# More dummy products ahead of the first layer in an eight-core graph network

## The chip, the cores and the metric

The kernel runs on the 8 cores of one Trainium2 chip. Each core has its own sixteen graphs and all the weights, and the cores don't talk to each other. The metric is the device time in microseconds of the slowest core. A profile is that of one execution, shown for its slowest core unless another is named.

## What is computed

Four graph layers, each inside `x = layernorm(x + layer(x, adj))`, on 128 graphs of 128 nodes with 256 features in float32:

```python
# layer 0: three graph convolutions
h = relu(adj @ (x @ W1) + b1); h = relu(adj @ (h @ W2) + b2); out = adj @ (h @ W3) + b3
# layer 1: hypergraph convolution 256 -> 512, relu, layer norm, hypergraph convolution 512 -> 256
# layer 2: attention scores masked by adj, softmax over the nodes, times v
# layer 3: attention-weighted hops, H = sum_k T^k x Wk + bk, relu
```

## The kernel before

Each core takes its sixteen graphs as eight pairs `p`. The work of a pair is cut into named steps on each engine: `ax` is adj times x, `h1` is that times W1, `s2` is the next layer's product with W2, `k` is a product for layer 1. The order of the steps of all pairs is written out by hand in one table for each engine (`PE_PLAN` and so on). `in_order` sorts a table by its numbers, and the engine issues the steps in that order; the numbers have no other meaning. TensorE begins with `setup_b1`, `setup_bk`, `setup_b3_b2` (biases spread over all partitions by products of one or three rows, lines 583 and 603), then `ax` of pair 0 (line 565), `h1` of pair 0, `ax` of pairs 1 and 2, `k` of pair 0 (line 677), `s2` of pair 0, `h1` of pair 1.

Large products are made from halves: `mm3` issues three products in fp32r, high by high, high by low and low by high (lines 550 to 552). `h1` and `s2` are four such triples, twelve records of 256 columns. `ax` uses plain float32 products, each of which stands as two records in the trace. After `ax`, ScalarE copies the bank to `axT_hi` and VectorE makes `axT_lo`, for which `h1` waits. After `h1`, ScalarE makes `h1T_raw` and `h1T_hi`, and VectorE `h1T_lo`, for which `s2` waits.

Eight PSUM banks are handed out in turn by `take`, which waits until the earlier user of the bank has been read; in the first eight turns there is nothing to wait for. Ahead of the table TensorE waits for the identity matrix and issues the dummy products, which nobody reads (`WARM_UP`, line 796). The DMA loads are issued by SyncE in their own order, and the bias rows by ScalarE's queue.

Of the kernel before, what the change touches and what calls it, by code (L numbers as in the profile page):

```python
# [20 lines left out]
F32R = mybir.dt.float32r  # L21

CORES = 8
WARM_UP = 3
P = 128
G = 2
EPS = 1e-5
# [211 lines left out]
def after(eng, signal, pair, k=None):  # L239

    if pair >= 0:
        eng.wait_ge(signal.of(pair), signal.at(pair, k))


def graph_block_kernel(nc, x, adjT, weights, out):
# [16 lines left out]
    def in_order(plan):  # L262

        steps = [(t, name, None) for name, t in plan.items() if name.startswith("setup")]
        steps += [(t[p], name, p) for name, t in plan.items() if not name.startswith("setup")
                  for p in range(PAIRS) if t[p] is not None]
        return [(name, p) for _, name, p in sorted(steps, key=lambda s: s[0])]

    with ExitStack() as ctx:  # L269
        def sb(name, shape, dtype=F32):  # L270
            return ctx.enter_context(nc.sbuf_tensor(name, shape, dtype))
# [20 lines left out]
        ident = sb("ident", [P, P])  # L292
# [238 lines left out]
        def _(pe):  # L531
            mm, turn = nc.tensor.matmul, nc.tensor.transpose
            ALL = slice(None)

            def take(step, p, k=0):

                turn_at = bank_turn[step, p][k]
                if turn_at >= len(banks):
                    held, held_p = takes[turn_at - len(banks)]
                    if held_p is None:  # L540
                        pe.wait_ge(*setup_read[held])
                    else:
                        after(pe, read[held][0], held_p, read[held][1])
                return banks[turn_at % len(banks)]

            def part(pair, *at):
                return pair[0][at], pair[1][at]

            def mm3(dst, lhsT, rhs, start, stop):
                mm(dst, lhsT[0], rhs[0], start=start, stop=False)  # L550
                mm(dst, lhsT[0], rhs[1], start=False, stop=False)  # L551
                return mm(dst, lhsT[1], rhs[0], start=False, stop=stop)  # L552
# [15 lines left out]
            def weigh(dst, srcT, w):  # L568
                for g in range(G):
                    for c in range(FC):  # L570
                        last = mm3(dst[:, g * F:(g + 1) * F], part(srcT, ALL, c, g, ALL), part(w, ALL, c, ALL),
                                   start=(c == 0), stop=(c == FC - 1))
                return last

            def rows_by(dst, srcT, w, g):
                for c in range(FC):
                    last = mm3(dst, part(srcT, ALL, c, g, ALL), part(w, ALL, c, ALL), start=(c == 0), stop=(c == FC - 1))
                return last
# [54 lines left out]

            def h1(p):
                bank = take("h1", p)
                pe.wait_ge(*lo_made["w1"])
                after(pe, ax_lo, p)
                for h in range(FC):
                    for c in range(FC):
                        last = mm3(bank[:, h * G * N:(h + 1) * G * N], part(w1, ALL, c, slice(h * P, (h + 1) * P)),  # L640
                                   part(axT[p], ALL, c, ALL, ALL), start=(c == 0), stop=(c == FC - 1))
                last.then_inc(h1_ps.sem, 1)
# [136 lines left out]
            def hop2_(p):  # L779
# [5 lines left out]
            steps = {  # L785
                "setup_b3_b2": b3_b2, "setup_b1": b1, "setup_bk": bk, "setup_w2_sums": w2_sums, "setup_wa": wa,
                "ax": ax, "h1": h1, "s2": s2_, "as2": as2, "s3": s3_, "gcn": gcn, "k": k, "kx": kx,
                "x2T": x2T_, "ak": ak, "score": score_row, "prob": prob_sum,
                "x3T": x3T_, "s_row": s_row, "hop1": hop1_, "hop2": hop2_,
# [4 lines left out]

            for _ in range(WARM_UP):
                mm(banks[-1][:, 0:P], ident[:], ident[:], start=True, stop=True)
# [8 lines left out]
        def _(act):  # L805
# [11 lines left out]
            def w2c_hi(_):  # L817
                act.wait_ge(mean_off, HC)
                copy(flat(w2c[0]), flat(raw["w2c"])).then_inc(hi_made["w2c"][0], 1)

            def hops_hi(_):
                act.wait_ge(*const_in["w_hop0"])
                for c in range(FC):
                    copy(w_hop01[0][:, c, :], w_hop_raw[c][:, 0:2, :].rearrange("p k n -> p (k n)"))
                    last = copy(w_s_hop2[0][:, c, 2:2 + F], w_hop_raw[c][:, 2, :])
                last.then_inc(hi_made["w_hop"][0], 1)
# [599 lines left out]
```

## Time and profile before

| | us |
|---|---|
| median of 3 runs (lowest, highest) | 240.04 (239.77, 240.5) |
| profiled execution | 239.75 |
| its span, slowest core (core 1) | 238.0 |
| spans of the eight cores | 235.5 to 238.0 |
| TensorE busy, share of the span | 220.6, 93% |
| VectorE, ScalarE, GpSimd busy | 176.0, 143.7, 114.1 |

The time is that of the whole execution, the span goes from the first to the last instruction of a core. A TensorE record's end is modelled, so records overlap; the distance between the starts of two records is what a product takes of the array. The granted clock is a share of 2.4 GHz, so that 0.50 is 1.2 GHz.

### The profile page before, as it was taken

To read this page: it belongs to the slowest core of one execution; us is meant where nothing else is said; L and a number is where in the kernel's file an instruction comes from. 1 tells how busy PE (TensorE), PEld (TensorE's weight loads), DVE (VectorE), ACT (ScalarE), POOL (GpSimd) and SP (SyncE) were. 2 spreads that over 40 slices of the span, in tenths; PEclk is the share of its full clock that TensorE was granted. 3 is DMA by queue.
4 is the path that set the end of the run, shared out by engine and by line. 5 is a ranking of instruction groups with operands and counts; after the bars stand their busy time and mean duration, and the time that the engine had idled before them with its cause. 6 is when DMAs were issued, how large, how long until landed. Compare 5 with 4: busy or idle time off the path is not lost. (4 is left out here: it accounts for less than half of the span.)

```text
span 238.0 us, 4864 instructions; the slowest of 8 cores (235.5 to 238.0 us)
## 1 busy us (share of the span) xinstructions
PE 220.6 (93%) x1472; PEld 202.5 (85%) x1472; DVE 176.0 (74%) x592; ACT 143.7 (60%) x311; POOL 114.1 (48%) x153
## 2 busy tenths in 40 slices
PE   4979999995999999999999999999999999999850
PEld 3678999995999998999899999898999989888740
DVE  0145366839685788988888889987899867994883
ACT  2164788555568835657465727756465776787714
POOL 1015268549259263885555124437085343525542
PEclk9999999999799999999999999999999999999997
DMA  5992224201000000000000000000000100111013
GB/s 118 314 295 93 66 61 55 66 3 44 22 1 3 0 1 3 1 3 0 1 3 0 0 3 1 0 0 4 1 4 0 44 3 9 36 44 47 1 45 132
DMA packets 8441, 9.11 MB, mean 38 GB/s; under 512 B 856, under 2 KB 7263, under 8 KB 8416
## 3 DMA queue, kind: packets, MB, share of 16 engines
q1 hardware_dynamic: 8404, 8.80, 12.7%
q8 instruction: 12, 0.20, 0.4%
q14 instruction: 13, 0.11, 0.2%
q10 hardware_dynamic: 12, 0.01, 0.0%
HBM read 6.70 MB, written 2.10 MB: 37 GB/s over the span
## 5 line engine op out<-in xcount | busy, mean ns | idle before, releaser
L1334 POOL TENSOR_TENSOR ln_rstd<-ln_var_eps,neg_half 128x2 f32<-128x2 f32 x32 | 22.8, 712 | 36.3 <-DVE ln_var_eps L1031 35.9
L851 ACT ACTIVATE x<-x,ln_shift,ln_rstd 128x256 f32<-128x256 f32 x48 | 26.1, 593 | 7.7 <-POOL ln_shift L1338 7.5
L550 PE MATMUL bank<-w2c_hi,hT_hi 128*128 128x256 f32 x64 | 19.0, 297 | 0.0
L551 PE MATMUL bank<-w2c_lo,hT_hi 128*128 128x256 f32 x64 | 18.0, 281 | 0.0
L552 PE MATMUL bank<-w2c_hi,hT_lo 128*128 128x256 f32 x64 | 18.0, 281 | 0.0
L1021 DVE BATCH_NORM_STATS2 ln_stats<-x 128x6 f32<-128x256 f32 x48 | 17.7, 411 | 0.0
L1360 POOL TENSOR_TENSOR y<-y,bk_sum 128x512 f32<-128x512 f32 x8 | 10.3, 1285 | 14.3 <-ACT y L811 14.3
L1317 POOL TENSOR_TENSOR incT_w<-incT,edge_inv 128x256 f32<-128x256 f32 x8 | 5.8, 722 | 22.5 <-DVE edge_inv L1091 22.5
L1346 POOL TENSOR_TENSOR x<-x,b_b_rows 128x512 f32<-128x512 f32 x8 | 10.3, 1285 | 8.6 <-DVE x L1187 5.5
L1123 DVE SCALAR_TENSOR_TENSOR h_act<-bank,deg_inv,hyp_b_row 128x512 f32<-128x512 f32 x16 | 11.9, 743 | 3.2 <-issue 2.2
L550 PE MATMUL bank<-w_hop_hi,x3T_hi 128*128 128x512 f32 x32 | 14.0, 436 | 0.0
L550 PE MATMUL bank<-hyp_w1T_hi,kxT_hi 128*128 128x512 f32 x32 | 13.4, 417 | 0.0
L1042 DVE TENSOR_TENSOR axT_lo<-bank,axT_hi 128x512 fp32r<-128x512 f32 x8 | 5.5, 687 | 10.2 <-ACT axT_hi L811 10.2
L551 PE MATMUL bank<-w_hop_lo,x3T_hi 128*128 128x512 f32 x32 | 12.7, 395 | 0.0
L551 PE MATMUL bank<-hyp_w1T_lo,kxT_hi 128*128 128x512 f32 x32 | 12.6, 395 | 0.0
L552 PE MATMUL bank<-hyp_w1T_hi,kxT_lo 128*128 128x512 f32 x32 | 12.6, 395 | 0.0
L552 PE MATMUL bank<-w_hop_hi,x3T_lo 128*128 128x512 f32 x32 | 12.6, 395 | 0.0
L811 ACT ACTIVATE y<-bank 128x512 f32<-128x512 f32 x16 | 9.5, 591 | 5.0 <-PE bank L552 4.8
L905 ACT ACTIVATE h_act<-h_act 128x512 f32<-128x512 f32 x16 | 10.0, 624 | 3.9 <-DVE h_act L1123 3.9
L1334 POOL TENSOR_TENSOR lnh_rstd<-lnh_var_eps,neg_half 128x2 f32<-128x2 f32 x8 | 5.5, 693 | 13.9 <-DVE lnh_var_eps L1031 13.9
L550 PEld LDWEIGHTS bank<-w2c_hi,hT_hi 128*128 128x128 f32 x64 | 12.1, 189 | 0.1
L551 PEld LDWEIGHTS bank<-w2c_lo,hT_hi 128*128 128x128 f32 x64 | 12.1, 189 | 0.1
(181 smaller groups left out, 838.9 us busy)
## 6 DMA issues: line engine op xcount, KB each, us to landing
x_in<-in_x SPq DMA_DIRECT2D x8, 256.0 KB, 4.1
out<-y SPq DMA_DIRECT2D x8, 256.0 KB, 2.2
adjT<-in_adjT SPq DMA_DIRECT2D x8, 128.0 KB, 2.4
x<-in_w SPq DMA_DIRECT2D x3, 256.0 KB, 5.9
qkv<-in_w_hop SPq DMA_DIRECT2D x2, 384.0 KB, 9.5
h_act<-in_hyp_w1T SPq DMA_DIRECT2D x1, 512.0 KB, 8.9
y<-in_hyp_w2T SPq DMA_DIRECT2D x1, 512.0 KB, 9.9
w_qkv_raw<-in_w_qkv SPq DMA_DIRECT2D x1, 384.0 KB, 11.6
```

The source lines that it names most:

```text
L550: mm(dst, lhsT[0], rhs[0], start=start, stop=False)
L551: mm(dst, lhsT[0], rhs[1], start=False, stop=False)
L552: return mm(dst, lhsT[1], rhs[0], start=False, stop=stop)
L811: return nc.scalar.activation(dst, src, ACT.Copy)
L851: nc.scalar.activation(buf[p][:, g, :], buf[p][:, g, :], ACT.Identity, bias=shift[n][p][:, g:g + 1], scale=rstd[n][p][:, g:g + 1]).then_in ...
L905: nc.scalar.activation(h_act[p][:, g, :], h_act[p][:, g, :], ACT.Relu).then_inc(relu_sb.sem, 1)
L1021: v.bn_stats(stats[n][p][:, g, :], src).then_inc(stated[n].sem, 1)
L1123: v.scalar_tensor_tensor(h_act[p][:, g, :], bank_of(f"widen{g}", p)[:, 0:DH], deg_inv[p][:, g:g + 1], hyp_b1_row[:], ALU.mult, ALU.add).th ...
L1317: gp.tensor_tensor(incT_w[p][:, :, 0:N], incT[p][:], edge_inv[p][:].unsqueeze(2).broadcast_to([P, G, N]), ALU.mult).then_inc(inc_w_made.se ...
L1334: gp.tensor_tensor(rstd[n][p][:], var_eps[n][p][:], neg_half[:], ALU.pow).then_inc(rooted[n].sem, 1)
L1346: gp.tensor_tensor(x2[p][:], x1[p][:], both(hyp_b2_row), ALU.add).then_inc(xx_half.sem, 1)
L1360: gp.tensor_tensor(y[p][:], y01[p][:, :, 0:F], both(bk_sum[:]), ALU.add).then_inc(y0_made.sem, 1)
```

## The change

`WARM_UP` goes from three to eight. A table `FILLS` and a function `keep_busy` are new; `h1` calls it between its `take` and its waits, and only for pair 0 does it issue anything: six products of the identity with itself into the bank that `h1` is about to overwrite. The results are not read.

```diff
-WARM_UP = 3
+WARM_UP = 8
+FILLS = {("h1", 0): 6}
...
+            def keep_busy(bank, step, p):
+
+                for _ in range(FILLS.get((step, p), 0)):
+                    mm(bank[:, 0:P], ident[:], ident[:], start=True, stop=True)
...
             def h1(p):
                 bank = take("h1", p)
+                keep_busy(bank, "h1", p)
                 pe.wait_ge(*lo_made["w1"])
                 after(pe, ax_lo, p)
```

## Rows read from the trace of the kernel before

**Rows 1.** Span and mean granted clock of three cores.

```profile
core 1: 238.0 us, clock 0.985
core 2: 236.4 us, clock 0.985
...
core 5: 235.5 us, clock 0.992
```

**Rows 2.** Timeline of core 1: start us, length us, engine, line, records, idle before.

```profile
1.53 1.65 PE L796 MATMUL bank<-ident 128*128 128x128 f32 x6 [1.53 <-POOL ident L1274]
5.09 2.04 PE L583 MATMUL bank<-rows,ones 1*128 1x512 f32 x2 [1.92 <-DMA rows<-in_hyp_b]
...
9.62 2.08 PE L565 MATMUL bank<-adjT,x_in 128*128 128x128 f32 x8
13.20 0.55 PE L550 MATMUL bank<-axT_hi,w_hi 128*128 128x256 f32 x1 [1.50 <-DVE axT_lo L1042]
...
15.90 3.60 PE L565 MATMUL bank<-adjT,x_in 128*128 128x128 f32 x16
19.31 0.64 PE L677 MATMUL bank<-incT_w,incT 128*128 128x129 f32 x4
19.70 0.36 PE L550 MATMUL bank<-w_hi,h1T_hi 128*128 128x256 f32 x1
19.90 0.28 PE L551 MATMUL bank<-w_lo,h1T_hi 128*128 128x256 f32 x1
20.02 0.28 PE L552 MATMUL bank<-w_hi,h1T_lo 128*128 128x256 f32 x1
...
59.54 0.71 PE L677 MATMUL bank<-incT_w,incT 128*128 128x129 f32 x4 [2.59 <-DVE axT_lo L1042]
```

**Rows 3.** Stretches of core 1: length, TensorE busy, then granted clock, DMA share, GB/s.

```profile
5.09:11.50 6.41, 6.41 (x16) 1.00 0.99 312
19.31:56.90 37.59, 37.59 (x303) 1.00 0.20 48
60.00:64.00 4.00, 4.00 (x22) 0.57 0.01 5
```

**Rows 4.** The same on core 5: TensorE's timeline, and one stretch.

```profile
13.23 0.55 PE L550 MATMUL bank<-axT_hi,w_hi 128*128 128x256 f32 x1 [1.50 <-DVE axT_lo L1042]
...
15.93 2.23 PE L565 MATMUL bank<-adjT,x_in 128*128 128x128 f32 x16
18.00 0.61 PE L677 MATMUL bank<-incT_w,incT 128*128 128x129 f32 x4
18.61 0.36 PE L550 MATMUL bank<-w_hi,h1T_hi 128*128 128x256 f32 x1
...
56.00:62.00 6.00, 3.52 (x28) 3.39 (x29) 5.44 (x10) 2.78 (x6) 2.25 (x3) 1.00 0.26 66
```

**Rows 5.** TensorE's timeline on core 2.

```profile
3.87 2.04 PE L583 MATMUL bank<-rows,ones 1*128 1x512 f32 x2 [0.69 <-DMA rows<-in_hyp_b]
...
11.97 0.55 PE L550 MATMUL bank<-axT_hi,w_hi 128*128 128x256 f32 x1 [1.50 <-DVE axT_lo L1042]
14.68 3.34 PE L565 MATMUL bank<-adjT,x_in 128*128 128x128 f32 x16
17.86 0.61 PE L677 MATMUL bank<-incT_w,incT 128*128 128x129 f32 x4
18.22 0.36 PE L550 MATMUL bank<-w_hi,h1T_hi 128*128 128x256 f32 x1
```

**Rows 6.** ScalarE and VectorE between h1 and s2 of pair 0, core 1.

```profile
16.20 0.84 ACT L863 ACTIVATE h1T_raw<-bank,vec_cols 128x256 f32<-128x256 f32 x2 [1.77 <-PE bank L552]
...
17.74 0.69 DVE L1042 TENSOR_TENSOR h1T_lo<-h1T_raw,h1T_hi 128x512 fp32r<-128x512 f32 x1 [2.25 <-ACT h1T_hi L811]
```

**Rows 7.** Load of x of pair 2: its issue (start, length), then median us to landing.

```profile
5.14 1.15 SPq L482 DMA_DIRECT2D x_in<-in_x  x1
x_in<-in_x SPq DMA_DIRECT2D x1, 256.0 KB, 8.6
```

## The prediction

> **What bounds the kernel now.** I read the cores' spans first, then TensorE's timeline of the opening, its busy time and granted clock in the stretches after it, and the same rows on two faster cores. Core 1 is the slowest at 238.0 us and the execution took 239.75, so 1.75 us lies outside the span; the median of the three runs, 240.04, is 0.29 above that [rows 1]. TensorE is the engine that never rests: from 19.31 to 56.90 it is busy for all of the 37.59 us on core 1, and its first idle stretch is the 2.59 us that end at 59.54, where the product on `incT` comes up behind VectorE's `axT_lo` [rows 2, 3]. So a product that starts later or earlier at 19.7 moves what follows by as much. Three cores show how exactly: from the first product of s2 of pair 0 (19.70, 18.22 and 18.61 us) to the end of the span it is 218.3 us on core 1, 218.2 on core 2 and 216.9 on core 5 [rows 1, 2, 4, 5]. I take that product as the milestone, and the sum is made there.
>
> Core 5 is 1.3 us shorter behind the milestone. Its granted clock is 1.00 from 56 to 62 us, where core 1's is 0.57 on the mean of 60 to 64 [rows 3, 4]. With levels 0.5 and 1 that is 4 x 0.43 / 0.5 = 3.4 us at 1.2 GHz, right behind the idle stretch, and core 1 pays 1.3 us for it.
>
> **The clock at the start.** The column of the granted clock reads 1.00 from 5.09 us on [rows 3], and the spacing of the products says otherwise. The sixteen records of `ax` from 15.90 to 19.31 on core 1 lie 3.41/16 = 0.213 us apart [rows 2], and core 5 runs most of the same ones (below) at half that: so 0.213 is the 1.2 GHz level and 0.11 the 2.4 GHz one. The first triple of `s2` on core 1 has its products 0.12 apart from 19.90 on [rows 2], so the rise came just before, at about 19.35. The engine had worked without idle from 13.20 until then: a lag of 6.15 us. On core 5 work began at 13.23; its sixteen took 18.00 - 15.93 = 2.07 us, which is three at 0.213 and thirteen at 0.11, so the rise came at 16.6, a lag of 3.3 us [rows 4]. What sets the place between 3.3 and 6.15 no row shows, so each core keeps its own lag in my sum. The work from 5.09 to 11.5 on core 1 was 6.4 us without idle too, and no rise came of it: the first 4.5 us of it are products with one or three rows of weights (`rows` and its like) [rows 2, 3]. I therefore count a stretch only from the first 128-row product, the `ax` at 9.62.
>
> **Part 1, five more dummies at first.** A dummy makes two records, so the three are x6, the eight x16. Six took 1.65 us of which the last 0.42; its start was 2.76, ten more at 0.213 put the sixteenth at 4.89 and the array is free at 5.10 [rows 2]. The next product (`rows`, b1) waited for its DMA until 5.09 on core 1: the cost there is 0.01 us. On core 2 it started at 3.87 [rows 5], so 1.23 us of delay lie bare there. But core 2 ends 1.6 us ahead of core 1 [rows 1], so this is paid out of slack. If the cover were gone on core 1 too, that is, if its DMA came at 3.87, the same 1.23 us would show, from below it can't be less than 0.
>
> **Part 2, six fills ahead of the first layer's product.** `take` has no wait in this turn, so the twelve records follow `ax` of pair 0 at once. That one runs to 11.70 by its modelled end, and the next can start 0.19 sooner, as 15.90 + 3.60 against 19.31 shows: 11.51. At the 1.2 GHz spacing the fills take 12 x 0.213 = 2.56 us and end at 14.07; `h1` now starts at 13.20, when `axT_lo` is there [rows 2]. So the idle 1.50 us hide most of it and 0.87 us stand out. If the clock were already up they would take 1.28 and end at 12.8, at no cost. The bounds are 0 and 0.87 and I take 0.87, since the rise is later than 14.07 on core 1 (below). No other engine issues or waits for anything new. Behind the fills in TensorE's queue stand `h1`, `ax` of pairs 1 and 2, `k` and `s2`.
>
> **Part 3, what the fills bring.** The stretch of 128-row work without idle begins at 9.62 instead of 13.20, 3.58 us earlier. With core 1's lag of 6.15 the rise is at 15.77 instead of 19.35. `h1` takes 15.90 - 13.20 = 2.70 us at the low clock [rows 2], so it would end at 16.77; the 1.00 us of it behind the rise takes half, so it ends at 16.27. Before it was 15.90: the first layer's product itself comes later by 0.37. The gain lies behind it. Sixteen `ax` and four `k` records, 15.90 to 19.70 = 3.80 us before, take about 2.1 us at the high clock. Then another thing is last: `s2` waits for the chain through ScalarE (`h1T_raw` from 16.20) and VectorE (`h1T_lo` 17.74, 0.69 long) [rows 6], which these engines take just as long for. Core 5, whose clock rose early, shows its length: from 15.93 to 18.61 = 2.68 us [rows 4]. So `s2` starts at 16.27 + 2.68 = 18.95 instead of 19.70: 0.75 us earlier. `ax` of pair 2 would start at about 17.2; its load, issued at 5.14 and 8.6 us on its way, is there by 13.8, or by 14.9 if the count begins at the issue's end [rows 2, 7], so DMA does not stop it.
>
> **The sum.** +0.01 +0.37 and then -1.13 between the end of `h1` and `s2` (2.68 for 3.80): -0.75. The fall of the clock behind the idle stretch near 57 us stays, since the stretch comes from VectorE and not from the start. 239.75 - 0.75 = 239.0 against the profiled execution; with the 0.29 to the median, 239.3. Other cores may gain less (core 2 loses: its sixteen took 17.86 - 14.68 = 3.18 us, fourteen of them at 0.213, so its rise was at 17.6, a lag of 5.6 [rows 5]; with `ax` at 9.63 its `h1` ends near 16.0 and `s2` starts at 18.7 instead of 18.22), but 18.7 still lies ahead of 18.95.
>
> The Trainium skill, page "TensorE: Matmul & The Clock Gate", Part 1, says that the array is throttled by default, that sustained activity releases it, and that the warm-up is a matter of time and not of the number of products. By that rule alone the eight dummies, which run straight into the setup products, would make one stretch from 1.53 on. The 6.4 us without a rise speak against it here; what it would give is rival 3.
>
> **Rival 1, the slowest cores also lose the fall near 57 us** (chance 0.15). Core 5 had about the same idle stretch and no fall, so it can be missed. It is worth 1.3 us on a core: 239.3 - 1.3 = 238.0 if every slow core misses it, but the slowest counts, and of the three cores shown here one did, so 238.0 to 239.1.
>
> **Rival 2, the fills do not help the clock, and only their 0.87 us remain** (0.14; this is the one on the slow side). The mechanism is products on the identity, nearly all zeros, which no row shows ahead of a rise: the sixteen `ax` records that stand ahead of it on core 1 have the same shape but real data. If the rise stays at 19.35, the 0.87 us pushed past it are run at double rate: +0.43, 240.5. If it is pushed along with the start of `h1` (14.07 + 6.15 = 20.2), it is +0.87, 240.9. It decides as soon as the rise on the slow cores comes later than about 18.4: all at 0.213 the 20 records behind `h1` end at 16.77 + 4.26 = 21.03, and half of what lies behind the rise comes off, so (18.4 + 21.03) / 2 = 19.7, today's start of `s2`.
>
> **Rival 3, the eight dummies lift the clock on every core** (0.05). Then the setup's 4.53 us take 2.27, `ax` starts at 7.37, `h1` about 2.65 later (0.95 for `ax`, 1.70 for the chain), ends at 11.5; `ax` of pair 2 waits for its load at 13.8, and `s2` starts near 15.1: -4.6, 235.4. The dummies' stretch, 3.57 us, is longer than core 5's lag but shorter than core 1's, so it may come on single cores; the slowest sets the time.
>
> **Rival 4, nothing to measure** (0.16): the slowest core is one whose setup DMA comes late, or whose lag is long whatever is put ahead, and the gain of 0.75 shrinks to 0.3 or less: 239.7 to 240.1.
>
> My own case has 0.50, with its own range 238.9 to 239.7.
>
> **How the numbers follow.** About 0.3% (0.72 us) is what a measurement here can tell from no change, so faster begins below 239.32. My case lies on that line: 0.25 on each side. Faster: 0.25 + 0.15 + 0.05 = 0.45. Same: 0.25 + 0.16 + 0.06 from rival 2's cheaper price = 0.47. Slower: 0.08. The range leaves out rival 3, the lower part of rival 1 and the dearer price of rival 2: 238.3 to 240.5.
>
> **What would show it.** Part 1: b1 at 5.1 us on every core. Part 2: twelve records from 11.5 on, no idle ahead of `h1`, `h1` at about 14.1 on the slow cores. Part 3: spacing falls from 0.213 to 0.12 us between 12.9 and 15.8; `s2` of pair 0 between 18.0 and 19.0. Pass-through: 218.3 us from there to the end where the clock falls near 57 us, 216.9 where it doesn't. I am wrong if the spacing is still 0.213 beyond 16 us, if it is already 0.11 in the setup products, if a new idle stretch appears between 19 and 56 us, or if the idle stretch near 57 changes its length.

## The result

The change makes the kernel faster: 238.73 us (median of 20 runs, 237.82 to 240.41) against 240.14 of before (20 runs). The ratio is 0.9946 with a 95% interval of 0.9931 to 0.9961. The profiled execution took 238.72 us, its slowest core 236.7 of span against 238.0. The ratios here and below leave out runs in which a whole die, or a part of one, was at a lower granted clock: two of the twenty of before (265.7 and 265.8 us), for instance, and twelve of fourteen of the first kernel with fills near 57 us (257.7 to 261.4 us).

The spans of the changed kernel fall into two groups. Before, the eight lay between 235.5 and 238.0 us without such a gap.

```profile
core 0: 236.5 us, clock 0.985
core 1: 234.0 us, clock 0.977
core 2: 234.3 us, clock 0.971
core 3: 236.4 us, clock 0.984
core 4: 233.8 us, clock 0.977
core 5: 236.7 us, clock 0.985
core 6: 234.1 us, clock 0.978
core 7: 236.2 us, clock 0.985
```

The fast cores 1, 2, 4 and 6 have the lower mean clock. To see why, here is TensorE's timeline of core 5, the slowest (start, length, engine, line, records); line 803 is the dummies, line 550 the fills, lines 589 and 609 the setup products, line 571 `ax`, line 556 the high by high products, line 684 `k`.

```profile
1.53 3.78 PE L803 MATMUL bank<-ident 128*128 128x128 f32 x16 [1.53 <-POOL ident L1281]
5.24 2.07 PE L589 MATMUL bank<-rows,ones 1*128 1x512 f32 x2
7.11 1.05 PE L609 MATMUL bank<-bk_rows,ones 3*128 3x256 f32 x2
7.96 1.91 PE L589 MATMUL bank<-rows,ones 1*128 1x256 f32 x4
9.80 2.08 PE L571 MATMUL bank<-adjT,x_in 128*128 128x128 f32 x8
11.67 2.77 PE L550 MATMUL bank<-ident 128*128 128x128 f32 x12
14.09 0.56 PE L556 MATMUL bank<-axT_hi,w_hi 128*128 128x256 f32 x1
14.72 0.28 PE L556 MATMUL bank<-axT_hi,w_hi 128*128 128x256 f32 x1
15.07 0.28 PE L556 MATMUL bank<-axT_hi,w_hi 128*128 128x256 f32 x1
...
15.78 1.95 PE L571 MATMUL bank<-adjT,x_in 128*128 128x128 f32 x16
17.56 0.61 PE L684 MATMUL bank<-incT_w,incT 128*128 128x129 f32 x4
18.41 0.36 PE L556 MATMUL bank<-w_hi,h1T_hi 128*128 128x256 f32 x1 [0.24 <-DVE h1T_lo L1049]
```

The sixteen `ax` records from 15.78 to 17.56 are 0.111 us apart: the 2.4 GHz level. Before they were 0.213 apart on core 1 [rows 2]. The triples of `h1` are 0.35 apart from 14.72 on, so the rise came in the first of them, at about 14.5. The milestone, the first product of `s2` of pair 0, is at 18.41 instead of 19.70, and 0.24 us of idle stand ahead of it: the chain through ScalarE and VectorE is now the last to come. The rest of the span is 236.7 - 18.41 = 218.3 us, as before [rows 1, 2]. (The latest `s2` of the eight is core 3's, at 18.49.)

Core 1, one of the fast group:

```profile
1.53 3.58 PE L803 MATMUL bank<-ident 128*128 128x128 f32 x16 [1.53 <-POOL ident L1281]
5.48 1.09 PE L589 MATMUL bank<-rows,ones 1*128 1x512 f32 x2 [0.36 <-DMA rows<-in_hyp_b]
...
7.80 1.74 PE L571 MATMUL bank<-adjT,x_in 128*128 128x128 f32 x8
9.33 2.59 PE L550 MATMUL bank<-ident 128*128 128x128 f32 x12
11.68 0.37 PE L556 MATMUL bank<-axT_hi,w_hi 128*128 128x256 f32 x1
...
15.81 0.36 PE L556 MATMUL bank<-w_hi,h1T_hi 128*128 128x256 f32 x1 [0.24 <-DVE h1T_lo L1049]
```

Here the first setup product takes 0.93 us to the next one (`bk`, at 6.41) where core 5 needs 1.87: the clock had risen in the dummies, at about 4.8. It fell again at 8.2, in `ax` of pair 0, and this the column of the granted clock does show. The stretch from 7 to 15 us on cores 1 and 5 (length, TensorE busy, granted clock, DMA share, GB/s):

```profile
7.00:15.00 8.00, 8.00 (x54) 0.79 0.96 290
...
7.00:15.00 8.00, 8.00 (x33) 1.00 0.94 289
```

The engine was busy for all eight microseconds on core 1 and still spent 3.4 of them at half clock (0.21 x 8 / 0.5). The 1.00 of core 5 is the column's blind spot before a core's first rise: it was at 1.2 GHz until 14.5. Cores 2, 4 and 6 show the same 0.79. From here on I take a core's rise from the spacing of its records and a fall from the column. In the changed kernel four cores rise at 4.5 to 5.7 us, cores 1 and 4 in the dummies and cores 2 and 6 within 0.5 us behind them, and their `s2` starts at 15.60 to 15.81; the other four rise at 13.6 to 14.5 and start it at 18.14 to 18.49. Before, the eight rose at 16.5 to 19.4.

### The profile page after: what moved, and what is told of

It is laid out like the page before. It is cut to its first block and busy times, and to the rows that moved or that the text cites. A ratio compares the mean times of both kernels' runs of the same rounds, so it can differ in the third digit from the quotient of the medians.

```text
span 236.7 us, 4908 instructions; the slowest of 8 cores (233.8 to 236.7 us)
## 1 busy us (share of the span) xinstructions
PE 222.6 (94%) x1494; PEld 204.6 (86%) x1494; DVE 176.0 (74%) x592; ACT 143.7 (61%) x311; POOL 114.1 (48%) x153
## 5 line engine op out<-in xcount | busy, mean ns | idle before, releaser
L1367 POOL TENSOR_TENSOR y<-y,bk_sum 128x512 f32<-128x512 f32 x8 | 10.3, 1287 | 14.2 <-ACT y L818 14.2
L1353 POOL TENSOR_TENSOR x<-x,b_b_rows 128x512 f32<-128x512 f32 x8 | 10.3, 1285 | 8.6 <-DVE x L1194 5.5
L557 PE MATMUL bank<-w_hop_lo,x3T_hi 128*128 128x512 f32 x32 | 12.7, 395 | 0.0
L558 PEld LDWEIGHTS bank<-w2c_hi,hT_lo 128*128 128x128 f32 x64 | 12.1, 189 | 0.0
```

The lines of the kernel that those rows point to most:

```text
L1353: gp.tensor_tensor(x2[p][:], x1[p][:], both(hyp_b2_row), ALU.add).then_inc(xx_half.sem, 1)
L1367: gp.tensor_tensor(y[p][:], y01[p][:, :, 0:F], both(bk_sum[:]), ALU.add).then_inc(y0_made.sem, 1)
```

## Experiments

The theory of the prediction is called A: the gain is the fills', the dummies do nothing for the slow cores. The traces suggested B: the dummies pick out just the cores that would rise last. Each run is timed beside the kernel before; the ratio is to that.

**Dummies alone and fills alone.**

```diff
-FILLS = {("h1", 0): 6}
+FILLS = {}
```

> Eight dummies, no fills. Theory A (of the prediction: the dummies cost and bring nothing on the slow cores, all gain is from the fills): 240.1 us, no difference from before; the slowest core rises as late as before, at about 19.4 us. Theory B (the dummies raise the clock on just those cores that would otherwise rise last, and the fills do the rest): some cores rise between 4.5 and 5.7 us, none of the others later than about 18.0, against 19.35 before; s2 of pair 0 on the slowest core about 0.7 us earlier, 239.4 us.

Measured: 238.96 us, ratio 0.9966 (0.9945 to 0.9988). The time is 0.4 us below what theory B said. Five cores rose in the dummies or up to 0.7 us behind them (4.6 to 5.9 us), fell 3.4 us later and rose again at 14.8 to 16.2; the other three rose at 16.7 to 17.4. No core rose as late as four of the eight did before (18.0 to 19.4). Core 1, the slowest, with its `s2` 0.84 us earlier than in [rows 2]:

```profile
9.80 2.08 PE L571 MATMUL bank<-adjT,x_in 128*128 128x128 f32 x8
16.08 2.57 PE L571 MATMUL bank<-adjT,x_in 128*128 128x128 f32 x16
18.49 0.61 PE L684 MATMUL bank<-incT_w,incT 128*128 128x129 f32 x4
18.86 0.37 PE L556 MATMUL bank<-w_hi,h1T_hi 128*128 128x256 f32 x1
```

The latest `s2` of this run is core 3's, at 19.23, only 0.47 us earlier than 19.70. That core missed the fall near 57 us, as core 2 did, and so ended at 235.9; a part of what this profile gains is that luck.

```diff
-WARM_UP = 8
+WARM_UP = 3
```

> Three dummies, six fills. Theory A: all of the gain of the change, 238.7 us, since the slow cores' gain is the fills' alone. Theory B: no core rises in the dummies, and the latest rise of the eight goes up to 16 us where both parts together show none beyond 14.53; s2 of pair 0 on the slowest core near 18.95 and 239.3 us, the sum of the prediction. Single cores near 234 us of span vanish under B.

Measured: 239.39 us, ratio 0.9969 (0.9952 to 0.9985). No core rose in the dummies, and no span is below 235.2. Six cores rose at 12.8 to 14.0 and two later, at 14.9 and 15.9. The latest is core 1, which is also the slowest (237.7 us). Its `s2` is at 19.38 where theory B said 18.95, since its `ax` began at 10.44:

```profile
5.81 2.04 PE L589 MATMUL bank<-rows,ones 1*128 1x512 f32 x2 [2.63 <-DMA rows<-in_hyp_b]
...
10.44 2.08 PE L571 MATMUL bank<-adjT,x_in 128*128 128x128 f32 x8
12.30 2.77 PE L550 MATMUL bank<-ident 128*128 128x128 f32 x12
16.74 1.95 PE L571 MATMUL bank<-adjT,x_in 128*128 128x128 f32 x16
18.52 0.61 PE L684 MATMUL bank<-incT_w,incT 128*128 128x129 f32 x4
19.38 0.36 PE L556 MATMUL bank<-w_hi,h1T_hi 128*128 128x256 f32 x1 [0.24 <-DVE h1T_lo L1049]
```

Theory A is out: the dummies alone gain 0.3% where it said nothing. The fills alone gain 0.3% and not 0.54, though here the two intervals overlap. Each part is worth some 0.3% and together they are worth about the sum. The late rises of the fills-only run (14.9, 15.9) did not come up in the profiles of the change: its four cores that missed the rise in the dummies, and eight more such cores in two later kernels with the same opening, rose at 13.0 to 14.6. The spans of more runs say the same: with the fills alone the slowest core takes 237.0 to 238.0 us in each of the eleven runs that the ratio counts, with both parts 236.9 or less in fifteen of twenty. That the dummies catch just the late ones fits these counts, but it is not shown core by core, since no execution can be seen both with and without them. Core 1's late DMA (5.81 here, 5.09 before) has a share in its lateness too, and I did not separate the two.

**More dummies.**

```diff
-WARM_UP = 8
+WARM_UP = 14
```

> Fourteen dummies and six fills. Theory B says that eight dummies raise only some cores because they stop at 5.1 us. Fourteen would run to 7.7 us at the low clock, so every core rises in them, between 4.4 and 7.8 us; the setup products behind them bring a fall on every core; s2 of pair 0 on the slowest core near 17.3 us instead of 18.49, 237.6 us. Theory A (dummies are pure cost on the slow cores): six more are 2.56 us more ahead of the setup products, 241 us.

Measured: 238.38 us, ratio 0.9950 (0.9930 to 0.9971). Every core rose in the dummies, between 4.7 and 7.5 us, as B has it. Core 3:

```profile
1.53 6.04 PE L803 MATMUL bank<-ident 128*128 128x128 f32 x28 [1.53 <-POOL ident L1281]
7.49 1.12 PE L589 MATMUL bank<-rows,ones 1*128 1x512 f32 x2
```

Six more dummies cost 2.25 us here instead of 2.56 at the low clock, and the setup behind them runs at full rate. But six cores fell again, at 8.9 to 11.0 us, two of them in the setup and four in the `ax` or the fills behind it. Two ran the same setup and kept the clock to 56 us, where theory B had a fall on every core. `s2` on the slowest core is at 18.05 and not at 17.3, and the time is 0.8 us above the forecast. Against eight dummies the 0.35 us are within the intervals.

**Setup products moved back.** b1, bk and b3_b2 go behind `s2` of pair 0 in TensorE's table (ScalarE's copies of b1 and b3_b2 behind its `s2`).

```diff
-    "setup_b1": 3.47,
-    "setup_bk": 4.33,
-    "setup_b3_b2": 4.77,
+    "setup_b1": 13.00,
+    "setup_bk": 13.02,
+    "setup_b3_b2": 13.01,
...
-    "setup_b1": 7.43,
-    "setup_b3_b2": 7.92,
+    "setup_b1": 14.50,
+    "setup_b3_b2": 14.51,
```

> The change with the three setup products of one and three rows (b1, bk, b3_b2, 4.5 us at the low clock) moved behind s2 of pair 0 on TensorE and behind h1 on ScalarE, so that ax of pair 0 follows the dummies when its load is there, near 5.8 us. Theory B and the reading that products of one row do not hold the clock up: no core falls back between 8 and 12 us, h1 of pair 0 starts near 10, ax of pair 2 waits for its load until 13.8 to 14.9, s2 of pair 0 near 16.0 on all cores, 236.3 us. Rival: the clock goes with any work, rows or not, then the setup products were no obstacle and only their 4.5 us go, which the load of pair 2 covers anyway; 236 to 237 us as well, but the fall between 8 and 12 us would then be seen here too. A second rival is that ScalarE or GpSimd waits for the biases they bring and gives the gain back, 238.7 us.

Measured: 240.67 us, ratio 1.0046 (1.0027 to 1.0065): slower, the time was forecast wrong. The clock did what B said up to that place: no core with a rise in the dummies falls between 8 and 12 us. Then, on four cores, it falls where the setup products now stand. Core 3, the products and then the granted clock of 5 to 18 and 18 to 22 us:

```profile
16.05 1.98 PE L589 MATMUL bank<-rows,ones 1*128 1x512 f32 x6
17.88 0.63 PE L609 MATMUL bank<-bk_rows,ones 3*128 3x256 f32 x2
```

```profile
5.00:18.00 13.00, 10.00 (x72) 1.00 0.95 299
18.00:22.00 4.00, 4.00 (x18) 0.57 0.39 145
```

On four cores the fall moved along with the products of one and three rows, from 7.9 to 9.1 us in the change to 18.3 to 19.7 here, in the last of them or up to 1.2 us behind, though the engine is busy in both. But cores 0 and 1 ran the same block, from 15.90 and 16.56 us, and kept the clock. This is core 1 from 14 to 20 us (length, TensorE busy, granted clock, DMA share, GB/s); its first rise is at 10.3, so the 1.00 holds:

```profile
14.00:20.00 6.00, 6.00 (x40) 1.00 0.79 257
```

So such a block can bring a fall and does not always do so; what decides it no row shows. Two further cores fell at 12.9 and 14.9, near the idle stretch in which `ax` of pair 2 waited for its load, up to 2.3 us, and again behind 21 us.

The falls are not the larger part of the loss. Core 1, without one there, needs 235.8 - 14.96 = 220.8 us from `s2` to the end, 2.6 more than in the change. The block itself takes 2.35 of them (16.56 to 18.91 us) and now stands behind the milestone, so some 0.3 us are left for all else, the copies on ScalarE included. A core with a fall needs 222.5, another 1.7. `s2` came at 14.3 to 16.1 us, and the slowest core, 5, is the one that fell before it: 16.13 + 222.5 = 238.6.

**Setup products spread.**

```diff
-    "setup_b1": 3.47,
-    "setup_bk": 4.33,
-    "setup_b3_b2": 4.77,
-    "ax": (5.63, 10.05, 11.29, ...
+    "setup_b1": 14.30,
+    "setup_bk": 20.92,
+    "setup_b3_b2": 18.30,
+    "ax": (5.63, 10.05, 12.90, ...
...
+FILLS = {("h1", 0): 6, ("s2", 0): 6}
```

ScalarE's copies move to 14.60, 22.60 and 19.00, and `s2` calls `keep_busy` as `h1` does.

> The change with the three setup products taken apart and each put between dense steps (b1 behind h1 of pair 1, b3_b2 behind k of pair 1, bk behind h1 of pair 2), ax of pair 2 moved behind s2 of pair 0 so that its load is there, and six more fills ahead of s2 of pair 0. If it was the block of low-row products that brought the fall at 18 to 20 us in the kernel with the setup later, no core falls before 56 us here; s2 of pair 0 near 13.0 us on all cores, and the slowest core ends 2 to 4 us earlier than with the change, 235 to 237 us. If the falls come from something else, they are seen again between 15 and 25 us, and the time is 239 to 241 us.

Measured: 238.47 us, ratio 0.9952 (0.9934 to 0.9970). Core 0, a slow one:

```profile
7.00:55.00 48.00, 48.00 (x365) 1.00 0.40 114
55.00:66.00 11.00, 8.41 (x59) 0.84 0.12 36
```

(The first rise of core 0 is at 10.1 us, so the column speaks only from there.) No core fell before 56 us, as forecast, though the same products now stand from 16.6 us on. Three things were changed at once, the products taken apart, `ax` of pair 2 later and six more fills, so this run does not say which of them kept the clock. `s2` of pair 0 came at 12.7 to 14.35 us, yet the time is within the intervals of the change's: the setup's work (some 2.4 us at the high clock) and `ax` of pair 2 (some 0.9) are now behind the milestone, where core 2 needs 222.3 us instead of 218.3, and the gain of 2 to 4 us that I expected is not there. By `kx` of pair 0 core 2 of this kernel is at 52.52 and core 5 of the change at 53.20: of 4.7 us 0.7 are left.

**The fall near 57 us.** The first try put eight more products behind `take` of `k` of pair 3:

```diff
+FILLS = {("h1", 0): 6, ("k", 3): 8}
...
                 bank = take("k", p)
+                keep_busy(bank, "k", p)
```

> The change and eight more products on the identity ahead of k of pair 3, in the idle stretch of 2.6 us near 57 us. If the fall of the clock behind that stretch costs 1.3 us, as the prediction read from core 5: granted clock 1.00 from 50 to 66 us on every core, length from s2 of pair 0 to the end 217.0 instead of 218.2, 237.4 us. Rival: the idle stretch ends with VectorE's work anyway and what follows is waiting for others too, then 238.7 us as the change. If the fills run past the stretch: up to 0.5 us later than that.

Measured: 240.02 and 240.45 us, ratio 1.0019 (0.9983 to 1.0055). The forecast was wrong. The trace of core 6 shows my mistake: the fills stand behind the same idle stretch.

```profile
57.66 3.63 PE L550 MATMUL bank<-ident 128*128 128x128 f32 x16 [2.59 <-DVE axT_lo L1050]
61.12 0.61 PE L685 MATMUL bank<-incT_w,incT 128*128 128x129 f32 x4
```

It is `take` that waits: the bank belongs to `ax` of pair 6, which VectorE has yet to read. The fills take 3.46 us at half clock and cover nothing: from `s2` to the end it is 219.8 to 220.0 us on the eight cores, some 1.7 more than in the change, since the slow stretch now falls on them and not on work that counts. The second try writes them ahead of that wait, into a bank already read:

```diff
+                if ("k", p) in FILLS:
+                    after(pe, h2_sb, p)
+                    keep_busy(bank_of("as2", p), "k", p)
                 bank = take("k", p)
```

> The change, with ten products on the identity in the idle stretch near 57 us, written into a bank that is already read (that of as2 of pair 3), so that they do not stand behind the wait for the bank that made the stretch. If the fall behind the stretch costs 1.3 us: idle 2.6 gone or under 0.5, no fall near 57 us on any core, 217.0 us from s2 of pair 0 to the end instead of 218.2, 237.4 us. Rival: others are as late there and nothing is gained, 238.7 us.

Measured: 237.46 us, ratio 0.9919 (0.9896 to 0.9942). Core 5, the stretch before and after 57 us, and the fills:

```profile
50.00:57.00 7.00, 7.00 (x61) 1.00 0.00 0
57.00:66.00 9.00, 8.63 (x67) 1.00 0.17 44
```

```profile
55.53 2.39 PE L550 MATMUL bank<-ident 128*128 128x128 f32 x20
58.30 0.71 PE L687 MATMUL bank<-incT_w,incT 128*128 128x129 f32 x4 [0.37 <-DVE axT_lo L1052]
```

The same core of the change from 57 to 66 us:

```profile
57.00:66.00 9.00, 7.72 (x51) 0.81 0.15 44
```

No core falls near 57 us. `k` starts at 58.30 where the change has 58.28, so the fills delay nothing; all the gain lies behind. From `s2` to the end it is 235.1 - 18.45 = 216.7 us. That is the 1.3 us of the prediction's reading of core 5 [rows 3, 4] and 0.3 more. On all eight cores it is 216.7 to 217.0, where the change has 217.9 to 218.5.

**Combinations.** The same ten fills on the kernel before alone, on fourteen dummies, and on the spread setup.

```diff
-WARM_UP = 8
-FILLS = {("h1", 0): 6, ("k", 3): 10}
+WARM_UP = 3
+FILLS = {("k", 3): 10}
```

> The kernel before with nothing but the ten fills near 57 us. The fall there has nothing to do with the opening: 240.0 - 1.3 = 238.7 us, the opening's clock as before (rise between 16.5 and 19.4 us). Rival: the gain of the fills near 57 us depends on the shorter opening, then under 0.5 us.

Measured: 238.68 us, ratio 0.9955 (0.9938 to 0.9971). The opening is as before, `s2` on the slowest core at 20.12, and 236.9 - 20.12 = 216.8 us behind it: independent of the opening.

> Fourteen dummies, six fills at the first layer and ten fills near 57 us. If independent: 238.38 - 1.3 = 237.1 us; s2 of pair 0 at 18.1 us or earlier on every core. Rival: the longer opening only moves the slow cores by less than can be measured, 237.5 us.

Measured: 236.74 us, ratio 0.9875 (0.9857 to 0.9893), the fastest kernel of the study; its four runs lie within 236.63 and 236.86. It is 0.4 us below the forecast. `s2` starts at 15.35 to 18.07. From 60 to 225 us on core 5 the clock never falls, nor on any other core:

```profile
60.00:225.00 165.00, 163.56 (x1102) 1.00 0.03 9
```

> The kernel with the setup products spread, with the ten fills near 57 us in the free bank as well. If the two are independent: no granted clock below 1.00 between 12 and 225 us on any core, 238.47 - 1.3 = 237.2 us. Rival: the fall near 57 us hid another wait in this order, then 237.5 us or more, as with the fills and the change alone.

Measured: 237.29 us, ratio 0.9896 (0.9875 to 0.9918), as forecast, and no better than the plain fourteen dummies.

## Why the prediction came out as it did

The direction and the range of 238.3 to 240.5 held; the likeliest time, 239.3, was 0.6 us too high, since my case of 0.75 us gain at the milestone met 1.29 (19.70 to 18.41). The range of that case, 238.9 to 239.7, missed: 238.73 lies where I had put rival 1, which did not occur, so that the whole range held is in part luck. I had also given "same" 0.47 and "faster" 0.45. And one of my signs of being wrong came up: on four cores the spacing was already that of the high clock in the setup products.

- **What bounds it.** Held. The rest of the span behind the milestone is 218.3 us on the slowest core, 218.2 on core 1 (234.0 - 15.81) and 217.9 on core 3, as before. An earlier `s2` passes through whole.
- **Part 1.** The cost was small as forecast: b1 starts at 5.24 us on the slowest core, 0.14 later than the 5.10 of the sum, and at up to 6.24 on a core whose DMA came late. What failed is the claim that it brings nothing: a stretch was counted only from the first `ax`, and rival 3, the dummies lifting the clock, was priced only for all eight cores at once. It came on four of the eight (`s2` at 15.6 to 15.8), not as far as that rival's 15.1, because those cores fell back at 7.9 to 9.1 us. Since the slowest core sets the time, I put this at no worth; the run with the dummies alone shows 0.3%.
- **Part 2.** Held in time: twelve records at 11.67, `h1` at 14.09 against 14.07. The idle 1.50 us is gone.
- **Part 3, the term that was mis-sized.** The rise was put at 15.77 with core 1's own lag of 6.15 us behind the first `ax`. On the slowest core it was 14.5 - 9.80 = 4.7, and no core of the profile that rose only then had more. `h1` therefore ended at 15.78 instead of 16.27, and the milestone followed by the same chain, 2.63 us against 2.68: 18.41. With the fills alone a lag of 5.4 us did occur (15.9 - 10.44) and the time was 239.39, near my sum of 239.3. In kind the sum was that of the fills. That the time fits so well is in part luck, as `s2` came at 19.38 and not at 18.95, behind a late `ax`. The 0.66 us to 238.73 are about what the dummies add, with intervals that overlap.
- **The fall near 57 us** stayed on all eight cores, as the sum had it; rival 1 didn't occur. Its price of 1.3 us was about right. The medians of kernels with and without the fills there differ by 1.2 to 1.3 us in three pairs (238.73 and 237.46, 238.47 and 237.29, 239.90 and 238.68) and by 1.6 in the fourth (238.38 and 236.74). The kernels of a pair were not all timed together, and their ratios to the kernel before differ by 0.0027 to 0.0075, which is 0.6 to 1.8 us. The traces are narrower: 1.3 to 1.6 us from `s2` to the end.
- **Rival 2**, products on the identity do not count, is out: cores 1 and 4 rose with nothing but such products behind them. The Trainium skill, page "TensorE: Matmul & The Clock Gate", Part 1, says that sustained activity releases the clock, as a matter of time. The dummies agree with it, with rises at 4.78 us on core 1 and 4.48 on core 4. What follows qualifies it: on core 1 TensorE was busy from 7 to 15 us without a gap and the clock fell at 8.2.

**What stays open.** Five of the twenty runs of the change took 239.8 to 240.4 us, each with one core, once two, of 237.7 to 238.4 us at a mean clock of 0.979 where neighbours of 236.5 had 0.985. That is some 3 us more at half clock, but no such core was profiled. A second fall near 57 us would look so. But the change with ten fills there has such runs too: two of its six (238.19 and 238.5 us) have a core of 236.2 and 236.3, where the slowest core of the other four takes 235.1 or 235.2, and no core of its profile falls near 57 us. If the rest behind `s2` is 216.7 there as well, that core started it at about 19.5 (an estimate), so a late opening fits better; it is argued, not shown. With fourteen dummies and the ten fills the four runs have no core above 235.0. And which core rises in the dummies differs from run to run, which no row explains.

## What to carry to other kernels

On a kernel of many cores a dummy that helps only some of them can still be worth its place (0.3% here), since it may help the ones that would have set the time: price it on the distribution of the cores, not on the slowest one of one profile. An idle stretch of TensorE in the middle, though it can't be shortened, can be filled for the clock's sake. It cost nothing here with the products ahead of the wait and in a bank that nobody waits for, and was worth nearly as much as the whole change (0.9955 and 0.9946). A block of small products with one or three rows can bring a fall of the clock, so look for one in the trace behind it; and before moving such work, count what it costs at its new place, which was more than the falls here.

## What was not expected of the hardware

- The clock falls while TensorE is busy without a gap: at 7.9 to 9.1 us on four cores of the change, in the `ax` and the fills behind the setup products, and at 18.3 to 19.7 us on four cores when those products were moved there. Cores that ran the same block without a fall stand beside them, two with fourteen dummies and two with the setup moved.
- All eight cores can hold 1.00 of the clock from 60 to 225 us with TensorE 99% busy (163.56 of 165 us on core 5 of the fastest kernel).
- The column of the granted clock reads 1.00 from the start of a core's record to its first rise, at 14.5 us on core 5, while its products run at 1.2 GHz.
